# First maxima of an attention moved into the last six units of the expert stage before it, with denser preparation steps

**Profiler page.** One profiled execution on the slowest core, in us unless ns is written; L12 is line 12 of the kernel. 1 busy time (PEld: TensorE's weight loads), 2 busy tenths in 40 slices (PEclk: granted clock), 3 DMA queues, 4 the chain that ended last, 5 costly groups with the idle time before them and its releaser, 6 DMA issues.

```text
span 1305.4 us, 26314 instructions
## 1 busy us (share of the span) xinstructions
PE 1087.1 (83%) x10021; PEld 691.4 (53%) x10150; DVE 855.9 (66%) x2193; ACT 739.7 (57%) x1501; POOL 689.0 (53%) x688
## 2 busy tenths in 40 slices
PE   4478988989996899999798987779888969888876
PEld 2235555555654454555465644445555537666765
DVE  3666766767634896445378865558878764664697
ACT  3246665756674642444576646656776746555455
POOL 2246555655685531545376766624454545554366
PEclk9789998999997899999799999988998979989988
DMA  4000100000002100000000000010000000000000
GB/s 164 0 2 18 33 12 23 18 17 18 24 27 39 41 2 1 2 1 1 15 1 1 2 2 2 2 33 1 1 1 1 2 1 1 2 2 1 2 10 26
DMA packets 9352, 17.80 MB, mean 14 GB/s; under 512 B 5004, under 2 KB 5730, under 8 KB 8892
## 3 DMA queue, kind: packets, MB, share of 16 engines
q1 hardware_dynamic: 9228, 16.12, 4.4%
HBM read 14.52 MB, written 1.05 MB: 12 GB/s over the span
## 4 chain that ended last, share of the span: by engine, by line
PE 57%; DVE 22%; POOL 8%; issue 7%; ACT 5%; SPq 1%; DMA 0%; POOLq 0%; another core or an unknown queue 0%; DVEq 0%; ACTq 0%
DVE xn L267 3%; PE ps L1060 3%; PE ps L309 3%; POOL P L1098 3%; PE ps L2161 3%; DVE mx L1277 2%; PE ps L2151 2%; PE ps L2152 2%; PE ps L2150 2%; PE ps L1340 2%; PE ps L738 2%; PE ps L1268 2%; PE ps L1342 2%; DVE mx L752 2%; POOL work L2450 2%
## 5 line engine op out<-in xcount | busy, mean ns | idle before, releaser
L1098 POOL TENSOR_TENSOR P<-P 128x512 bf16<-128x512 f32 (+1 forms) x304 | 354.4, 1179 | 237.9 <-ACT P L1081 236.1
L1078 ACT ACTIVATE P<-ps 128x512 bf16<-128x512 f32 (+1 forms) x272 | 161.5, 594 | 85.1 <-PE ps L886 34.8
L1081 ACT ACTIVATE P<-ps 128x512 f32<-128x512 f32 (+1 forms) x272 | 161.8, 595 | 21.2 <-POOL P L1098 21.0
L1277 DVE TENSOR_REDUCE mx<-ps 128x1 f32<-128x589 f32 x128 | 96.6, 767 | 74.7 <-PE ps L1271 73.0
L752 DVE TENSOR_REDUCE mx<-ps 128x6 f32<-128x462 f32 x144 | 79.9, 579 | 55.0 <-PE ps L742 32.6
L2360 POOL TENSOR_SCALAR work<-work 128x512 f32<-128x512 f32 x36 | 35.0, 971 | 97.4 <-DVE work L2318 97.4
L2027 POOL TENSOR_TENSOR work<-work 128x512 bf16<-128x512 f32 x48 | 55.8, 1162 | 46.7 <-ACT work L2000 46.4
L267 DVE TENSOR_SCALAR xn<-x,mv,rstd 128x128 f32<-128x128 f32 x128 | 67.2, 585 | 17.1 <-POOL rstd L283 17.1
L281 POOL TENSOR_TENSOR veps<-mv,epst 128x4 f32<-128x4 f32 x40 | 8.0, 199 | 113.4 <-DVE mv L257 113.4
L1268 PE MATMUL ps<-work,xh 128*128 128x512 bf16 x123 | 48.9, 400 | 21.6 <-DVE mx L1277 11.2
L2398 PE MATMUL ps<-fh,xh 128*128 128x128 bf16 x256 | 49.8, 235 | 15.7 <-DVE x L2527 13.1
(11 more groups left out here) (445 smaller groups left out, 3882.3 us busy)
## 6 DMA issues: line engine op xcount, KB each, us to landing
work<-in_fw SPq DMA_DIRECT2D x12, 503.0 KB, 3.5
pw<-in_pw SPq DMA_DIRECT2D x1, 2240.0 KB, 9.4
attn<-in_selB SPq DMA_DIRECT2D x4, 308.0 KB, 3.7
x<-in_x SPq DMA_DIRECT2D x1, 1024.0 KB, 5.1
attn<-in_g SPq DMA_DIRECT2D x1, 1024.0 KB
out_x<-x SPq DMA_DIRECT2D x4, 256.0 KB, 2.2
attn<-in_g SPq DMA_DIRECT2D x1, 512.0 KB
V<-in_selA SPq DMA_DIRECT2D x1, 308.0 KB, 3.3
```

The lines of the kernel that those rows point to most:

```text
L1078: nc.scalar.activation(Ph[n % 3][0:rows, :], src, ACT.Exp, **kw)
L1081: nc.scalar.activation(Pf[n % 2][0:rows, :], src, ACT.Exp, **kw).then_inc(s["ex"], 1)
L1098: nc.gpsimd.tensor_tensor(Pl[n % 3][0:rows, :], Pf[n % 2][0:rows, :], Ph[n % 3][0:rows, :], ALU.subtract).then_inc(s["pl"], 1)
L1277: nc.vector.tensor_reduce(mx[:, q, h:h + 1], ps[:, p:p + 512 + KC], AX, ALU.max).then_inc(L[0]["mx"], 1)
```

**Timings so far.**

- median of 3 runs: 1308.81 us (1306.31 to 1311.44)
- the profiled execution: 1307.21 us, span 1305.4 us
- TensorE busy: 1087.1 us (83%)
- VectorE busy: 855.9 us (66%)
- ScalarE busy: 739.7 us (57%)
- GpSimd busy: 689.0 us (53%)
- TensorE busy, 720 to 740 us: 19.84 of 20 us, granted clock 1.00
- TensorE busy, 740 to 760 us: 15.79 of 20 us, granted clock 1.00
- TensorE busy, 760 to 780 us: 17.47 of 20 us, granted clock 1.00

**Computes.**

```python
# second feed-forward layer: shared expert and 8 routed ones
shared = silu(xf @ shared_w1.T) * (xf @ shared_w2.T) @ shared_w3.T
scores = sigmoid(xf @ router_w.T)          # top 2 of scores + expert_bias
gates = scores * mask
h1, h2 = split(einsum('td,ehd->teh', xf, w12), 2)
routed = einsum('teh,edh->td', silu(h1) * h2 * gates[:, :, None], w3)
x = x + shared + routed
# third attention: 16 heads of 8, keys from the context
w = softmax(einsum('bqhd,bthd->bhqt', q, k) * scale)
x = x + (einsum('bhqt,bthd->bqhd', w, v)) @ Wo.T
```

**Patch.** The 24 preparation steps stand in units 0, 1, 3, 5, 6, 8, 10, 11, ..., 38 instead of 0, 2, 4, ..., 46. The 12 first maxima of the attention stand in units 42 to 47, two in each, through bank 4 alone; the 12 matmuls that kept the clock between them are gone. On VectorE they follow the addition of unit g-3. The attention before the shared experts keeps its own at its head.

```diff
-        STEPS2 = {2 * k: k for k in range(24)}
+        STEPS2 = {5 * k // 3: k for k in range(24)}
...
-            return 1 if l == 3 and b else 2
+            return 1 if l == 3 and b or l == 2 and b == 0 else 2
+
+        def max_bank(l, b, j):
+
+            return 4 if l == 2 and b == 0 else j % max_banks(l, b)
...
-            o = bank(j % nb, n * KC)
+            o = bank(max_bank(l, b, j), n * KC)
...
-            pe.wait_ge(R["ml"], HB[l] + NH[l])
-            for j in range(12):
-                pe_max(pe, l, 0, j)
-                if l == 2:
-                    pe_keep_clock(pe, 1, spare=3)
-                if l == 1 and j == 9:
-                    pe_norm(pe, norm_ahead(l))
+            if l == 1:
+                pe.wait_ge(R["ml"], HB[l] + NH[l])
+                for j in range(12):
+                    pe_max(pe, l, 0, j)
+                    if j == 9:
+                        pe_norm(pe, norm_ahead(l))
...
-            for j in range(12):
-                if l == 1 and j == 3:
+            for j in range(12 if l == 1 else 0):
+                if j == 3:
                     dve_stats(dve, norm_ahead(l))
...
+        FIRST2 = {G1 - 6 + i: (2 * i, 2 * i + 1) for i in range(6)}
...
+                if g in FIRST2:
+                    if g == min(FIRST2):
+                        step_taken(pe, 2, 23)
+                        pe.wait_ge(R["ml"], HB[2] + NH[2])
+                    for j in FIRST2[g]:
+                        pe_max(pe, 2, 0, j)
...
                 product(g)
                 if g >= 3:
                     add(g - 3)
+                for j in FIRST2.get(g, ()):
+                    dve_max(dve, 2, 0, j)
```

More of the change, by code:

```diff
@@ L751, in dve_max @@
             dve.wait_ge(s["mxp"], b * 12 + j + 1)
-            nc.vector.tensor_reduce(mx[:, q, h0:h0 + n], bank(j % max_banks(l, b), n * KC).rearrange("p (h k) -> p h k", h=n),
+            nc.vector.tensor_reduce(mx[:, q, h0:h0 + n], bank(max_bank(l, b, j), n * KC).rearrange("p (h k) -> p h k", h=n),
                                     AX, ALU.max).then_inc(s["mx"], 1)
@@ L981, in residual @@
                 dve_res(dve, l, s, b)
-            for j in range(12):
-                if l == 1 and j == 3:
+            for j in range(12 if l == 1 else 0):
+                if j == 3:
                     dve_stats(dve, norm_ahead(l))
-                if l == 1 and j == 7:
+                if j == 7:
                     dve_scale(dve, norm_ahead(l))
```

**Outcome.** Slower: a run takes 1.1% more time than it did.

The kernel after takes 1321.81 us (1320.67 to 1325.22) where the kernel before took 1309.32 us: ratio 1.011, 95% interval 1.0092 to 1.0128, so it is slower by 1.1%. The span of the profiled execution is 1318.9 us instead of 1305.4.

What follows compares the result with a forecast made beforehand. TensorE was taken to set the shared-expert stage's pace, with a TensorE-VectorE ring in its last units. Preparation stalls of 9 us plus 3.5 us for the ring gave about 13 us slower: 1322 us, range 1311 to 1332 us.

Steps and rivals of the forecast that it cites:

- stalls of the preparation: Shared-expert stage: TensorE stands 2.2 us at each of 8 one-unit gaps, 17 us, of which 9 us counted as lost.
- the ring: Last six units: TensorE and VectorE wait for each other over two maxima, 4.5 us a unit; 3.5 us lost overall.
- Four units: Units of the last six with hidden matmuls: 4.5 us each for product, TensorE, maxima matmuls, reductions and handovers.
- The last two: Units of the last six without hidden matmuls: about 3.2 us each, leading with the other four from 744.17 to 768.6.
- The three additions behind them: After the last six units, before the casts: three additions of 1.1 us each, so casts start near 771.9.
- The other side, 1307 us: Shared-expert stage: other waits hide all step stalls, VectorE alone limits last units, casts 1.7 us earlier; no separate chance given.

**Why the total was right and its parts were not.**

The main cause: the maxima moved into the expert stage's last six units tie TensorE and VectorE into one ring of waits, and each unit takes the sum of both engines' work instead of the longer of the two. With the preparation's new distances alone, and the maxima left at the head of the attention, the kernel took 1303.99 us (ratio to before 0.9977); with the maxima moved as well 1321.81 us (1.011). In the trace the five units from the product of unit 42 to that of unit 47 took 8.9 us without the moved maxima and 26.0 us with them. That is 17.1 us lost, against 3.0 us regained between unit 47 and the casts, where the maxima had been (12.2 to 9.2 us).

The prediction was 1322 us, made of 9 us for stalls of the preparation and 3.5 us for the ring, on 1308.81. Step by step:

- **Preparation, 9 us: wrong.** It said that a step may start only when GpSimd has done its part of the step before, 4.5 us after the issue, so that TensorE stands 2.2 us at each distance of one unit. Run alone, the new distances made the kernel about 3 us faster (ratio 0.9977, interval 0.9957 to 0.9998). Some cost is there: up to unit 42 the stage took 0.5 us more than before, and in two further kernels with these distances, whose clock dipped there as it had before (0.91 from 680 to 700 us), 2.5 us more. But it is not the stall of the prediction. For this attention the next step waits for ScalarE's count only: ScalarE copies the bank to SBUF and GpSimd works from the copy. The trace after shows two steps in neighbouring units without a stall, 2.36 us apart, where two units and one step had taken 4.32 us before, that is 1.96 us for a unit and 0.40 for the step:

```profile
694.87 0.29 PE L462 MATMUL ps<-ch,Gh 128*128 128x308 bf16 x1
...
697.23 0.29 PE L462 MATMUL ps<-ch,Gh 128*128 128x308 bf16 x1
```

The copy that frees the bank ran in between, at 695.84 for 0.43 us, and GpSimd's part of that first step only at 699.57, after the second had been issued:

```profile
695.84 0.43 ACT L491 ACTIVATE work<-ps 128x308 f32<-128x308 f32 x1
```

```profile
699.57 0.76 POOL L535 TENSOR_TENSOR Ml<-work,Mh 128x308 bf16<-128x308 f32 x1
```

- **A gain that was not in the sum: 3.0 us.** Before, three value steps (of the 24 steps of the preparation, the last four make the value blocks) stand in units 42, 44 and 46, with some 0.8 us of matmuls on TensorE each. Three GpSimd instructions (0.50, 0.36 and 0.55 us in the chain of waits of the kernel before) stand ahead of the stage's last low half. With the new distances alone, unit 42 to the casts takes 21.2 us instead of 24.2. The gain in time is of the same size partly by chance: the stretch behind the casts, where nothing was changed, also came out 4.3 us shorter in that trace (532.8 and 537.0 us).
- **The ring: right in kind, mis-sized.** In it product, hidden and down matmuls and the two maxima of a unit follow one another. Four units were put at 4.5 us each; they took 4.8, 5.0, 4.5 and 6.4 us. The last two were put at 3.2 us, since they have no hidden matmuls; they took 5.3 us each. The three additions behind them were put at 3.3 us and took 3.9. From unit 42 to the casts the kernel took 11.0 us more than the kernel before, not 3.5.
- **Missed in it: the addition's wait.** TensorE's down matmuls of unit g-1 wait until VectorE has added unit g-3 and freed the bank. That addition stands on VectorE behind the product of unit g, which stands behind the maxima. With the hidden matmuls gone, this wait closes the ring, as TensorE's timeline of the kernel after shows at units 46 and 47:

```profile
768.93 0.26 PE L1969 MATMUL ps<-fh,work 128*128 128x128 bf16 x1 [2.46 <-DVE x L2103]
...
774.22 0.26 PE L1969 MATMUL ps<-fh,work 128*128 128x128 bf16 x1 [2.45 <-DVE x L2103]
```

- **Missed in it: the clock.** After several units with waits of 0.6 to 1.9 us, TensorE's granted clock fell from 1.00 to 0.50. Hidden and down matmuls of one unit took 3.6 us (761.38 to 765.01) instead of 2.0 (756.84 to 758.82), and three sets of down matmuls 1.2 us instead of 0.7 each: 3.3 us in all. With matmuls put in that only keep TensorE busy, the kernel took 1318.45 us (ratio 1.0082), and its last three units, at a clock of 1.00, took 4.8, 4.4 and 4.4 us. By these rows an estimate of the 7.5 us that the ring was put too low: some 3.5 us for the clock (6.4, 5.3 and 5.3 against 4.8, 4.4 and 4.4), some 2.3 us for the addition's wait (4.4 against 3.2, twice), the rest in the first units and the last additions. The added matmuls did not keep the clock up everywhere (0.71 from 760 to 765 us), and from unit 42 to the casts that kernel still took 32.8 us against 21.2 without the moved maxima: the clock is the smaller part. The Trainium skill, TensorE: Matmul & The Clock Gate, section "A second HAM failure mode: psum-queue depth-cycling", says of a measured kernel that frequent short idles of TensorE between groups of matmuls made the clock swing between its two levels. This trace agrees: the granted clock went 1.00, 0.66, 0.84, 0.50 in the four stretches of 5 us from 755 to 775 us.
- **That it is the waits and not VectorE's work: shown by order alone.** With the first of each unit's two maxima issued ahead of the hidden matmuls, and nothing else changed, the kernel took 1309.96 us (ratio 1.002), and VectorE's idle time ahead of the twelve reductions fell from 14.9 to 6.5 us. The clock does not make this: units 42 to 44 ran at 1.00 in both kernels and took 3.7, 4.1 and 3.4 us instead of 4.8, 5.0 and 4.5.
- **The other side, 1307 us**, supposed that VectorE alone limits the last units at 3.2 us each. Even with the first maximum ahead a unit took 3.4 to 4.1 us, as the second one still waits for TensorE. Its 3.2 us is no sum of its own terms either: product 0.67, addition 1.1 and two reductions of 0.54 give 2.9 us.

So the total of 1322 against 1321.81 us was luck: errors offset each other. From the stage's first product to unit 42 the kernel lost 0.5 us (2.5 at a like clock) and not 9, from there to the casts 11.0 us and not 3.5. Some microseconds are left that this does not account for: the ratio gives 14.4 us, the medians 12.5, the profiled spans 13.5, of which 1.7 lie ahead of the stage. The kernel with the new distances alone began the stage as late (638.51 us, after 638.65, before 636.98) and was still faster, so these 1.7 us are not laid to the change; their cause stays open.

Left open: what a second bank for the odd maxima would bring (VectorE is idle for 0.40 to 0.66 us ahead of each second reduction) was not tried. The 3 us that a full clock gave back in the trace with the first maximum ahead were not seen in the time (1312.24 us, ratio 1.0028).

**What to carry to other kernels.**

Work moved into a pipelined stage is priced by the order in each engine's queue, not by busy time: write down one unit as a ring (who waits for whom, in queue order), add waits for freed banks, and ask whether the small insert can be issued ahead of the long work that the other engine's next result gates. Before a bank's release is priced, read which engine's count the next writer waits for, as the last reader of the bank need not be the last engine to handle its data. And a change of two parts is worth splitting: here one part gains some 0.2%, and the other loses more than 1%.

**What the runs showed of the hardware.**

The granted clock of the kernel after first fell at about 761.5 us, although no single idle of TensorE since 745 us had been longer than 1.9 us; TensorE had been busy 2.54, 3.08 and 2.80 us in the three stretches of 5 us before the fall. In the kernel before, one such stretch with 2.25 us busy (755 to 760 us) stood alone between busier ones, and the clock stayed at 1.00. With the first maximum ahead and TensorE kept busy by extra matmuls it stayed at 1.00 too.

The same instructions ran at a different granted clock from one execution to the next: from 680 to 700 us three of the six traces show 0.91 and three 1.00. With the same distances of the preparation, the stretch from the stage's first product to unit 42 took 109.7 us in the two with the dip and 107.7 in the three without it.
